# A graph kernel: gathered node rows and their indices in two whole-step buffers, cell totals turned by VectorE's transposes

### What is the reference?

```python
x = layernorm(x + L0(x))      # per edge: two Silu layers and a third product on 8 radial values give
                              # 256 weights; they multiply x[src] and 4 edge attributes; the 32 results
                              # are summed by dst
x = layernorm(x + L1(x))      # three spline convolutions, each followed by a batch normalisation

# L0, per edge:
h = silu(silu(radial @ W1 + b1) @ W2 + b2) @ W3 + b3
messages = products of x[src], edge_sh and h          # 32 values per edge
agg = segment_sum(messages, dst, n_nodes)

# L1, per convolution:
z = einsum('nc,kco->nko', x, W)                       # 64 taps
msg = sum over 8 corners s of basis[:, s] * z[src, wi[:, s]]
agg = segment_sum(msg, dst, n_nodes) / count
x = batchnorm(leaky(agg + x @ R + b) + x)             # no leaky in the third
```

### What was edited?

`xg` and `idx` get a second buffer, each of a whole step, used by the parity of the step, with semaphores `x_in` for each parity. One load brings all 32 index columns of a step; it waits until the gathers of the step two before have landed, and it is issued a step earlier than before. Pool's gathers of step i wait until VectorE has used the same quarter of step i - 2. The per-cell totals are turned by VectorE's transposes of 32x32 blocks: in L0 straight from `R` (64 partitions) to `rts`, in place of eight TensorE products and a ScalarE copy; in L1 TensorE first adds the four partition groups with one product (`fold`, 512 columns, in place of four of 32 columns), and VectorE turns the 32x512 result, in place of the ScalarE copy. The stores then write whole rows; in L0 ScalarE copies the degrees, and a second store writes them. The order of the columns in `first_rows` changes with it.

```diff
-        idx = sb("idx", [P, STEP], I32)
+        idx = sb("idx", [P, 2, STEP], I32)
         meta = sb("meta", [P, META, STEP])
         carry = sb("carry", [P, STEP])
-        xg = sb("xg", [P, STEP, CH])
+        xg = sb("xg", [P, 2, STEP, CH])
...
-        rts = sb("rts", [P, 8 * CELL0])
+        rts = sb("rts", [2 * CH, ROW0])
...
-            def load_indices(i, before):
-
-                for half in range(2):
-                    for q in (2 * half, 2 * half + 1):
-                        if due(before(q)):
-                            sp.wait_ge(x_in[q], before(q))
-                        sp.sem_inc(loads_go, 1)
-                    sp.dma_start(idx[:, 16 * half:16 * half + 16],
-                                 src_table[:, ds(i * STEP + 16 * half, 16)]).then_inc(idx_loaded[half], 16)
+            def load_indices(phase, i, par, twice):
+
+                for q in range(4):
+                    if due(rows_in(path, par, q, phase, twice)):
+                        sp.wait_ge(x_in[par][q], rows_in(path, par, q, phase, twice))
+                    sp.sem_inc(loads_go, 1)
+                sp.dma_start(idx[:, par, :], src_table[:, ds(i * STEP, STEP)]).then_inc(idx_loaded[par], 16)
...
+            def l0_loads(i, par, twice, more=True):
 
                 load_radials(i, 0)
-                load_indices(i, lambda q: rows_in(path, q, 0, i))
                 load_radials(i, 1)
+                if more:
+                    load_indices(0, i + 1, 1 - par, twice)
                 load_meta(i, i, sh_table, 5, META)
                 load_carry(i - 1, i - 1)
...
+            def layer_loads(l, i, par, twice, more=True):
+
+                load_meta((l + 1) * STEPS + i, i, coord_table, 0, 3)
+                if more:
+                    load_indices(l + 1, i + 1, 1 - par, twice)
...
-                for i in range(2):
-                    load_meta(base + i, i, coord_table, 0, 3)
-                    load_indices(i, lambda q: rows_in(path, q, l + 1, i))
-                with sp.Fori(2, STEPS) as i:
-                    load_meta(base + i, i, coord_table, 0, 3)
-                    load_indices(i, lambda q: rows_in(path, q, l + 1, i))
+                load_indices(l + 1, 0, 0, 0)
+                load_indices(l + 1, 1, 1, 0)
+                store_nodes(x_rows, x_ready, WB * l, x_stored)
+                layer_loads(l, 0, 0, 0, False)
+                layer_loads(l, 1, 1, 2)
+                with sp.Fori(2, whole_pairs(2, STEPS - 1), 2) as i:
+                    layer_loads(l, i, 0, i)
+                    load_carry(base + i - 2, i - 2)
+                    layer_loads(l, i + 1, 1, i + 2)
+                    load_carry(base + i - 1, i - 1)
...
-            def gather_sources(table, n, group_free, rest=STEP):
+            def gather_sources(table, phase, par, twice, group_free, rest=STEP):
+                pool.wait_ge(idx_loaded[par], 16 * phase * steps_of(path, par) + 8 * twice)
+                pool.sem_inc(gathers_go, 1)
                 for q in range(4):
-                    if q % 2 == 0:
-                        pool.wait_ge(idx_loaded[q // 2], 16 * (n + 1))
-                    group_free(q)
-                    pool.sem_inc(gathers_go, 1)
+                    if group_free:
+                        pool.wait_ge(*group_free(q))
+                        pool.sem_inc(gathers_go, 1)
                     for r in range(QUART):
                         s = QUART * q + r
                         if s >= rest:
                             continue
-                        gather(xg[:, s, :], table, idx[:, s:s + 1]).then_inc(x_in[q], 16)
+                        gather(xg[:, par, s, :], table, idx[:, par, s:s + 1]).then_inc(x_in[par][q], 16)
...
+                def layer_gathers(i, par, twice):
+
+                    last = isinstance(i, int) and i == STEPS - 1
+                    free = (None if isinstance(i, int) and i < 2
+                            else lambda q: (xm_ready[2 * q + 1], l * STEPS + i - 1))
+                    gather_sources(x_rows, l + 1, par, twice, free, padded if last else STEP)
+
+                for i in range(2):
+                    layer_gathers(i, i, 2)
+                with pool.Fori(2, whole_pairs(2, STEPS - 1), 2) as i:
+                    layer_gathers(i, 0, i + 2)
+                    layer_gathers(i + 1, 1, i + 2)
...
             def l0_rows(i):
-                store_rows(i, slice(64, P), 8 * CELL0, 7, 16 * i)
-                act.dma_start(cells_at(first_rows, i, 2), rts[64:P, :].rearrange("p (q f) -> p q f", q=8)
+                act.wait_ge(rt_out, i + 1)
+                to = first_rows[ds(i * STEP, STEP), :].rearrange("i (h f) -> i h f", h=2)
+                act.dma_start(to[:, :, 0:HALF_F], rts[0:CH, 0:ROW].rearrange("p (h f) -> p h f", h=2)
                               ).then_inc(rows_stored, 16)
+                deg = rts[CH:2 * CH, ROW:ROW0]
+                nc.scalar.copy(deg, rts[CH:2 * CH, 0:ROW].rearrange("p (s c) -> p s c", c=CH)[:, :, 0]
+                               ).then_inc(deg_out, 1)
+                act.wait_ge(deg_out, i + 1)
+                act.dma_start(to[:, :, HALF_F:HALF0], deg.rearrange("p (h s) -> p h s", h=2)).then_inc(rows_stored, 16)
...
-                    if ch == 4 and with_rows:
+                    if ch == 6 and with_rows:
...
-                n = (l + 1) * STEPS + i
-                store_rows(n, slice(0, P), P, 7, rows0(path) + 16 * (n - STEPS))
-                act.dma_start(cells_at(agg_rows, i, 4), rts[:, 0:P].rearrange("p (q f) -> p q f", q=4)
-                              ).then_inc(rows_stored, 16)
+                act.wait_ge(rt_out, (l + 1) * STEPS + i + 1)
+                act.dma_start(agg_rows[ds(i * STEP, STEP), :], rts[0:CH, 0:ROW]).then_inc(rows_stored, 16)
...
-                    dve.wait_ge(rt_ready, n)
+                    dve.wait_ge(rt_out, n)
...
+            def turn_first(n):
+
+                dve.wait_ge(R_ready, n + 1)
+                if due(n):
+                    dve.wait_ge(rows_stored, 32 * n)
+                v.transpose(rts[:, 0:ROW], R[0:2 * CH].rearrange("p s i -> p (s i)")).then_inc(rt_out, 1)
+
+            def turn_layer(l, i):
+
+                dve.wait_ge(rt_ready, l * STEPS + i + 1)
+                dve.wait_ge(rows_stored, rows0(path) + 16 * (l * STEPS + i))
+                v.transpose(rts[0:CH, 0:ROW], ps[0:CH, 7, :]).then_inc(rt_out, 1)
...
                         at = at + SCAN
+                        turn_first(i - 1)
...
-                    dve.wait_ge(x_in[ch // 2], rows_in(path, ch // 2, l + 1, i + 1))
+                    dve.wait_ge(x_in[par][ch // 2], rows_in(path, par, ch // 2, l + 1, twice))
 
                     v.tensor_tensor(xm[:, ring], hat[:, its, 0, :].unsqueeze(3).to_broadcast([P, 4, GROUP, CH]),
-                                    xg[:, its, :].unsqueeze(2).to_broadcast([P, 4, GROUP, CH]),
+                                    xg[:, par, its, :].unsqueeze(2).to_broadcast([P, 4, GROUP, CH]),
                                     ALU.mult).then_inc(xm_ready[ch], 1)
                     if ch == 2 and with_scan:
                         scan(n - 2, prior + LINKS1, P)
+                    if ch == 4 and with_scan:
+                        turn_layer(l, i - 2)
...
-            def totals_by_cell(n, first):
+            def totals_by_cell(n):
 
                 pe.wait_ge(R_ready, n + 1)
-                if due(n):
-                    pe.wait_ge(rt_out, n)
-                if first:
-                    for q in range(8):
-                        tr = nc.tensor.matmul(ps[64:P, 7, CELL0 * q:CELL0 * q + CELL0], R[:, 2 * q:2 * q + 2, :].rearrange("p s i -> p (s i)"),
-                                              ident[:, 0:CELL0], start=True, stop=True, tile_position=(0, 64))
-                else:
-                    for q in range(4):
-                        tr = nc.tensor.matmul(ps[:, 7, CH * q:CH * q + CH], R[:, 4 * q:4 * q + 4, :].rearrange("p s i -> p (s i)"), fold[:],
-                                              start=True, stop=True)
-                tr.then_inc(rt_ready, 1)
+                nc.tensor.matmul(ps[0:CH, 7, :], fold[:], R[:].rearrange("p s i -> p (s i)"), start=True, stop=True,
+                                 tile_position=(0, 0)).then_inc(rt_ready, 1)
...
-                if with_totals:
-                    totals_by_cell(i - 1, True)
```

More of the change, by code:

```diff
@@ L37 @@
 ROW = J * CH
-CELL0 = CH + 1
-ROW0 = J * CELL0
+ROW0 = ROW + J
+HALF0 = ROW0 // 2
+HALF_F = ROW // 2
 TPW = (2, 3, 5, 6)
@@ L255, in graph_kernel @@
         meta_stored, src_stored, rad_stored = sem("meta_stored"), sem("src_stored"), sem("rad_stored")
[L256 removed]
+        idx_loaded, x_in = sems("idx_loaded", 2), [sems("x_in_even", 4), sems("x_in_odd", 4)]
         meta_loaded, carry_loaded, rad_loaded = sem("meta_loaded"), sem("carry_loaded"), sems("rad_loaded", 2)
@@ L266, in graph_kernel @@
```

(155 more changed lines are left out.)

8 lines of the change are left out of this document (removed).

### What does the profiler show before the change?

The page is one execution under the profiler, slowest core; times in us unless marked ns, Lnnn a source line. Parts: engine busy times, 40 slices in busy tenths (PEclk is TensorE's granted clock), DMA queues, the critical chain, the costliest instruction groups (busy, mean ns, idle before and its releaser), DMA issues.

```text
span 21132.3 us, 163286 instructions
## 1 busy us (share of the span) xinstructions
PE 13108.9 (62%) x48447; PEld 7265.7 (34%) x48447; DVE 9667.0 (46%) x16982; ACT 3305.4 (16%) x4009; POOL 11934.9 (56%) x12588
## 2 busy tenths in 40 slices
PE   7788888888855555555554555555555555555555
PEld 3333334333333333333333333333333333333333
DVE  5555555555543434343444444434444444444444
ACT  1111111111111111111111111111111111111111
POOL 5455555555546556556556565656555555555564
PEclk7666666666767777777777777777777777777777
DMA  1000000000010000000010000000000000000000
GB/s 32 13 14 15 14 14 15 14 14 15 15 22 14 14 14 14 14 14 14 14 22 14 14 14 14 14 14 14 14 14 22 14 14 14 14 14 14 14 14 21
DMA packets 953334, 323.73 MB, mean 15 GB/s; under 512 B 706215, under 2 KB 944836, under 8 KB 953028
## 3 DMA queue, kind: packets, MB, share of 16 engines
q0 software_dynamic: 404928, 220.40, 6.0%
q1 hardware_dynamic: 343020, 73.46, 1.7%
q10 hardware_dynamic: 205336, 29.28, 0.9%
HBM read 285.73 MB, written 36.46 MB: 15 GB/s over the span
## 4 chain that ended last, share of the span: by engine, by line
another core or an unknown queue 45%; PE 30%; issue 13%; ACT 7%; DVE 3%; ACTq 1%; DMA 0%; POOL 0%; SPq 0%; DVEq 0%; POOLq 0%
PE ps L1433 12%; PE ps L1341 6%; ACT big L718 6%; PE ps L1445 4%; PE ps L1357 3%; PE ps L1330 2%; PE ps L1324 2%; DVE big L974 1%; ACT big L642 1%; ACTq L725 0%; PE ps L1314 0%; ACT rts L619 0%; PE ps L1293 0%; DVE big L971 0%
## 5 line engine op out<-in xcount | busy, mean ns | idle before, releaser
L508 POOL DMA_INDIRECT xg<-x_rows,idx x9375 | 8867.7, 946 | 5989.0 <-issue 3186.8
L1433 PE MATMUL ps<-big 128*128 128x256 f32 x18816 | 5817.5, 469 | 4038.7 <-ACT big L718 2773.2
L1433 PEld LDWEIGHTS ps<-big 128*128 128x128 f32 x18816 | 4269.0, 236 | 6125.1 <-issue 4554.9
L1128 DVE TENSOR_TENSOR big<-ps,onehot 128x1024 f32<-128x1024 f32 x2352 | 2865.9, 1218 | 7046.8 <-remote 6514.5
L508 POOL DMA_INDIRECT xg<-in_x,idx x3125 | 2977.4, 953 | 2903.6 <-issue 1875.9
L718 ACT COPY big<-ps 128x1024 f32<-128x1024 f32 x2352 | 2356.5, 1013 | 11396.4 <-remote 8612.9
L1445 PE MATMUL ps<-big,w_taps 128*32 128x512 f32 x9408 | 2107.9, 713 | 2665.1 <-issue 1480.5
L1341 PE MATMUL ps<-w,big 65*128 65x256 f32 x6272 | 2432.7, 529 | 151.4 <-DVE big L974 136.3
L1341 PEld LDWEIGHTS ps<-w,big 65*128 65x128 f32 x6272 | 1519.2, 260 | 1866.7 <-issue 1533.0
L1133 DVE TENSOR_TENSOR big<-ps,xg 128x512 f32<-128x512 f32 x2352 | 1598.0, 679 | 0.0
L974 DVE TENSOR_TENSOR big<-ps,big 128x384 f32<-128x384 f32 x3136 | 1583.5, 546 | 0.0
(11 more groups left out here) (128 smaller groups left out, 4611.7 us busy)
## 6 DMA issues: line engine op xcount, KB each, us to landing
xg<-x_rows,idx POOLq DMA_INDIRECT x9375
xg<-in_x,idx POOLq DMA_INDIRECT x3125
agg_rows<-rts ACTq DMA_DIRECT2D x294, 64.0 KB
meta<-in_coord_t SPq DMA_DIRECT2D x294, 48.0 KB
idx<-in_src_t SPq DMA_DIRECT2D x784, 8.0 KB
big<-in_rad SPq DMA_DIRECT2D x196, 64.0 KB
meta<-meta_items SPq DMA_DIRECT2D x392, 32.0 KB
first_rows<-rts ACTq DMA_DIRECT2D x98, 66.0 KB
```

The costliest lines, as they stand in the source:

```text
L508: return nc.gpsimd.indirect_dma_start(out=dst_tile, out_offset=None, in_=table, in_offset=bass.IndirectOffsetOnAxis(ap=index, axis=0))
L1128: v.tensor_tensor(bm[:, ring], hat_outer[:, its].rearrange("p n c b -> p n (c b)").unsqueeze(3) .to_broadcast([P, 4, 16, J]), onehot[:, it ...
L1433: tr = nc.tensor.matmul(ps[:, 2 * (ch % 2) + r // 2, 256 * (r % 2):256 * (r % 2) + 256], xm[:, at].rearrange("p a c -> p (a c)"), bm[:, at ...
```

### What were the times without the change?

| what | value |
|---|---|
| median of 3 runs | 21,133.51 us (21,119.97 to 21,145.04) |
| the profiled execution | 21,134.15 us, span in the trace 21,132.3 us |
| PE busy | 13,108.9 us (62%) |
| Pool busy | 11,934.9 us (56%) |
| DVE busy | 9,667.0 us (46%) |
| ACT busy | 3,305.4 us (16%) |
| mean granted TensorE clock | 0.711 of full |
| chain that ended last | 45% another core or an unknown queue, 30% PE, 13% issue, 7% ACT, 3% DVE |

### What did the forecast say?

The prediction took Pool, waiting for its single buffer, to bound L1 and TensorE to bound L0. From 21,133 us it took 2,940 (L1) and 980 (L0), giving 17,210; it predicted 17,200 us, between 16,500 and 18,400.

### What happened to the run time?

The kernel now needs 5.5% more time.

| | before | after |
|---|---|---|
| median | 21,139.36 us (8 runs) | 22,300.78 us (8 runs, 22,274.23 to 22,344.63) |
| ratio to before | 1 | 1.0549, 95% interval 1.0533 to 1.0564 |
| L0, us a step | 60.0 | 70.8 |
| L1, us a step | 50.5 | 50.7 |

A forecast was written before the change was run, and what follows sets the result against it.

The forecast's parts named there:

- Pool waits 10.6 us a step in L1 for its single buffer, and a second buffer takes that away.: L1: ending Pool's wait for a quarter of the single buffer gives 40.5 us a step, saving 2,940 us.
- The gathers of a step take 39.9 us, Pool's floor.: Pool: 32 gathers, each 0.946 us with the next starting 0.30 us later, take 39.9 us a step.
- L0 is bound by TensorE, much of the time at half clock; the change fills its idle time: 50 us a step.: L0: filling TensorE's idle time and removing eight small products takes 60.3 us a step to 50, saving 980 us.
- Pool should run nearly without a stop.: Pool's gathers: with a whole step of lead Pool hardly stops and the other engines chase it; L1 at 40.5 us a step.
- The transposes, VectorE's wait for the folded totals and the second store cost little.: Engines with slack: the transposes, VectorE's wait and L0's second store add a few us a step and cost little.
- The way to end slower: L1 set by TensorE at half clock saves nothing, VectorE's wait adds 2.5 us, L0 takes 68 us: 22,620 us; slower 0.04.

### Why was the prediction wrong?

The prediction was 17,200 us, faster; the kernel took 22,300.78 us, slower. The chance given to slower was 0.04. The main cause: in the first stage (L0) the change turned Pool's runs of 8 to 16 gathers into runs of 32, 40 us long, and after some 15 us of such a run TensorE, VectorE and ScalarE stand nearly still until a few us after its end. L0 went from 60.0 to 70.8 us a step, 1,054 us in 98 steps, out of 1,177 us between the two profiled executions. This is shown by two runs that only add to Pool's waits and so break the long runs up. With Pool held one step behind VectorE, as before the change, L0 took 59.3 us a step and the kernel 21,252.71 us; with a wait for landed rows after each 8 gathers the changed kernel took 19,506.52 us, with 49.4 us a step in L0 and 48.9 in L1. What carries the hold-up from Pool to the others stays open.

Point by point:

- **"Pool waits 10.6 us a step in L1 for its single buffer, and a second buffer takes that away."** This step failed, and it was the largest term, 2,940 us. The idle time was there, and VectorE's use of the buffer did end it. But VectorE was late because Pool's own run had held it up. With the second buffer Pool's runs in L1 were as long as before (22 gathers in the mean), and L1 took 50.7 us a step after 50.5, where 40.5 was predicted. With only one of each eight gathers issued L1's other engines needed 23.8 us a step, so they were not slow in themselves. Pool's pause was the time in which they got their work done. No run here removed it; a wait for landed rows after each 8 or 16 gathers placed it better (48.9 and 48.4 us).
- **"The gathers of a step take 39.9 us, Pool's floor."** It held: a gather took 945 ns after 946 in L1. No run reached it with all its gathers: with a wait for landed rows after each 8, where Pool bounds both stages, a step is 39.9 us and four pauses that add some 2.3 us each.
- **"L0 is bound by TensorE, much of the time at half clock; the change fills its idle time: 50 us a step."** This failed with its sign: L0 went to 70.8 us. TensorE's busy share in the L0 stretch fell from 83% to 65%, and the granted clock from 0.68 to 0.66. In one L0 step of the kernel after, the clock stood at 0.50, its lower level of 1.2 GHz, from the 6 us slice in which TensorE had no work (0.00 us busy) on, and was still there in the first four slices after it worked again. With only one of each eight gathers issued the clock was 0.90 in L0 and 0.95 in L1, so the low clock came with the idle time. What part of the step it costs was not measured apart.
- **"Pool should run nearly without a stop."** This failed in L0: Pool stopped 31 us in every step, for the one index load of the step, which SyncE issues behind a radial load that waits for TensorE, and then found all 32 places free. With the index load issued ahead of the radial loads these stops and the runs of 32 went, but L0 took 59.0 us, hardly faster than the single buffer's 60.0.
- **"The transposes, VectorE's wait for the folded totals and the second store cost little."** It held: with all of this kept and Pool held one step behind VectorE, the kernel took 0.5% more than the one before.
- **The way to end slower** (22,620 us) named L1 saving nothing, which is what came, and L0 at 68 us, near the 70.8 measured. That its total is close is luck: it put both on TensorE at half clock, and its 2.5 us more a step in L1 were 0.2.

The sign was in the trace before the change. These are the two longest sums of waits between 7,000 and 10,000 us (us in total, times, longest), and the end of one run of gathers in L1:

```profile
ACT big L718 <- remote: 1765.3, 197, 27.5
DVE big L1128 <- remote: 1294.7, 161, 24.2
...
9039.82 0.94 POOL L508 DMA_INDIRECT xg<-x_rows,idx  x1 [0.31 <-issue]
9043.82 1.93 ACT L718 COPY big<-ps 128x1024 f32<-128x1024 f32 x2 [10.99 <-remote]
9044.17 0.69 DVE L885 TENSOR_TENSOR goes<-carry,not_first 128x512 f32<-128x512 f32 x1 [10.53 <-remote]
```

"Remote" is a releaser that the profile couldn't name. It has the largest share of the chain before, 45%, and it was taken for a queue; no run shows that it is one. ScalarE and VectorE were let go 0.35 us apart, some 3 us after Pool's last gather of the run. Of VectorE's 485 waits of over 8 us in L1, 351 ended between two runs, 4.2 us after the last gather in the median; the others ended inside a run, so the hold-up isn't complete. The prediction read Pool's rows alone, and took the pause before a gather for lost time without asking what the other engines did in the run ahead of it.

### What carries over to other kernels?

When one engine's idle time is to be filled, look first at what the others do while it is busy: if they stand still then, its pauses are their working time, and a deeper buffer need not win them. Here breaking the gathers into runs of 8 by a wait for landed rows made the kernel before 6.4% faster; the second buffer and the rest of the change added between 0.4% and 1.5% to that. The Trainium skill ("Trainium Kernel Development and Optimization", Best Practices) advises to double-buffer so that DMA overlaps compute; here the second buffer alone won no overlap, since L1 took 50.7 us a step with two buffers and 50.5 with one.

### What did the runs show of the hardware?

A run of indirect gathers from Pool, one of 128 rows of 128 bytes every 1.25 us, leaves the other engines free for some 8 to 16 us and then nearly stops TensorE, VectorE and ScalarE until some 3 to 6 us after its end (medians by engine and stage, before and after). In runs of 32 (L0, after) VectorE's starts fall after 16 us, from 5.2 to 1.4 in 4 us; in runs of 15 to 17 (L0, before) they fall after 8 us, from 9.2 to 2.8. The gathers themselves don't slow down (945 to 967 ns in all runs), and the DMA engines were busy at most 11% in the 6 us slices of one run of 32. In L0 runs of 8 with pauses of 2.3 us showed no standstill; runs of 16 with such pauses did.

The hold-up reaches more than these three engines. SyncE's register and semaphore instructions that began over 15 us into a run of L0 took 698 ns in the median in the kernel after; all others there took 29 ns, and so did those with the wait for landed rows after each 8 gathers. In one L0 step a first-layer product of TensorE is on record as ended at 3070.56 us, but ScalarE's use of it began at 3099.73 us, and SyncE's load that waits on such a product was issued at 3099.92 us. With only one of each eight gathers issued, ScalarE began 0.04 us after this product's end in nearly every case.

The Trainium skill ("SBUF — State Buffer", Who interferes with whom) says that only the port pair of VectorE and GpSimd is contended, and that a DMA never contends with a compute engine. The Trainium skill (same section) counts TensorE and ScalarE as sharing with no one. In one run of 32 gathers in L0 both are idle for 18 us on end (0.00 us busy from 3078 to 3096 us) while gathers go on, so the measured hold-up isn't covered by that rule. It isn't shown to lie in SBUF's ports either. What carries it, a path of the descriptors, the semaphores' updates, the fetching of instructions or the profiler's own records, was not tried and stays open. All times here come with the profiler's records, so no run tells how an execution without them behaves.
